# A recommender tower on one core: dense layers as whole 128-column matmuls, dense features joined by TensorE

## The chip, the cores and the metric

The program runs on one core of a Trainium2 chip. The metric is device time in microseconds (us), from one launch to its end, and less is better. TensorE (PE in the profile) multiplies matrices into PSUM, VectorE (DVE) and ScalarE (ACT) work on elements, GpSimd (POOL) issues the gathers here, and SyncE (SP) issues most loads. The profile lists TensorE's weight loads as an engine of their own, PEld, since they can run beside matmuls.

## What is computed

For each of 512 samples, 40 rows of 32 numbers are taken from 40 tables. Each of the 780 pairs of fields is joined by its own 32x32 matrix, 16 dense features are appended, and three layers follow, all in float32:

```python
e = jnp.stack([tbl_0[ids[:, 0]], ..., tbl_39[ids[:, 39]]], axis=1)
iidx, jidx = jnp.triu_indices(num_fields, k=1)
z = jnp.einsum('bpd,pde,bpe->bp', e[:, iidx, :], bilinear_matrices, e[:, jidx, :])
h = jnp.concatenate([z, dense_ctx], axis=1)
h = jnp.maximum(h @ W_top1 + b_top1, 0.0)     # 796 -> 512
h = jnp.maximum(h @ W_top2 + b_top2, 0.0)     # 512 -> 256
y = h @ W_top3                                # 256 -> 1
```

## The kernel before

The 40 fields form 10 groups of four, so one group's embeddings fill 128 partitions (4 x 32). Work on pairs is cut into 50 **units** (UNIT), each a pair of groups (t, u). A unit k has three steps on three places:

- TensorE multiplies group u by the unit's matrices into y_ps (L552). These are four matmuls that contract over 32 rows each and give 128 columns. They sit side by side in four row tiles of the array. The profile shows this form as 32*128, as eight records: a float32 matmul leaves two.
- VectorE multiplies y_ps by group t into prod (L455), in two halves. y_ps has three slots of a half each (Y_SLOTS), so the second half of unit k needs the first product of unit k-1 done (semaphore prod_done).
- TensorE adds prod over the 32 numbers of each field with a matrix of ones (sel) into z_ps (L567), two units later (LAG = 2). These are four matmuls that contract over 128 rows and give 32 columns each, in four column tiles; the form is 128*32.

Eight units fill one block of 128 rows of z. ScalarE copies a finished block from z_ps to z_t (L391) and signals z_out; seven blocks (BLOCKS) exist, the last with two units and the dense features. Block 6 is different: VectorE adds z_ps and the loaded dense_sb into z_t (L460) and signals z_last.

The first layer runs between the units as soon as blocks exist. AFTER["l1"] says after which unit each of its 20 steps stands; a step is one block of z_t by 128 columns of W_top1 into t_ps. ScalarE or VectorE takes a finished part to h1 (L374, L436). Block 5 is multiplied after the last units by late_blocks, block 6 after that, and the second layer behind it (8 steps). All of these go through by_columns, which cuts a 128-column step into four matmuls of 32 columns (L473), the form 128*32. The steps number 20 in the loop, 4 in late_blocks, 4 for block 6 and 8 in the second layer, 36 in all. The third layer (L589) uses full 128*128 weights.

Before the units, some tables are read by one-hot matmuls in bfloat16 (L521), with 24 warm-up matmuls of the form 128*128 ahead of them (L496). Nothing of this is touched. Each engine runs its own list in the order written; TensorE's list is schedule(). w1_sb and h1 lie in the memory of table and hot_id, so rows of the profile show the layers under those names.

Of the kernel before, what the change touches and what calls it, by code (L numbers as in the profile page):

```python
# [14 lines left out]
P = 128  # L15
# [150 lines left out]
    return what == "hot" and k in [picked(o) for o in range(HOTS)]  # L166


def bass_dlrm_tower(nc, ids, rows, hot_ids, numbers, negatives, hot_tables, dense, mats, w1, b1, w2, b2, w3, select, out):
    steps = schedule()  # L170

    fills = [s for s in steps if ends_bank(*s)]
# [27 lines left out]
    with ExitStack() as ctx:  # L200
# [6 lines left out]
        def sem(name):  # L207
            return ctx.enter_context(nc.semaphore(name))
# [11 lines left out]
        b1_sb = sb("b1_sb", [P, M1])  # L220
        b2_sb = sb("b2_sb", [P, M2])
        sel = sb("sel", [P, SEL_COLS + DIM])
        dense_sb = sb("dense_sb", [P, BATCH])
        hot_id = sb("hot_id", [P, HOTS, G * BATCH], I16)
        number = sb("number", [P, HOTS, MAX_ROWS])

# [54 lines left out]
        prod_done = sem("prod_done")  # L281
        sum_done = sem("sum_done")
        z_out = sem("z_out")
        z_last = sem("z_last")
        l1_done = sem("l1_done")
        l1_added = sem("l1_added")
        l1_out = sem("l1_out")
# [19 lines left out]
        @block.sync  # L307
        def _(sp):
            def load_mats(c):
                sp.dma_start(m_sb[:, MAT0[c]:MAT0[c + 1], :], mats[:, MAT0[c]:MAT0[c + 1], :]).then_inc(mats_in[c], 16)  # L310

            def load_hot_ids(o):
                sp.dma_start(hot_id[:, o, :], hot_ids[:, o, :]).then_inc(hot_id_in[o], 16)  # L313

            def load_tables(o):
                cols = slice(0, HOT_ROWS[o] * DIM)
                sp.dma_start(table[:, o, :, cols], hot_tables[:, o, :, cols]).then_inc(table_in[o], 16)

            sp.dma_start(ids_sb[:], ids).then_inc(ids_in, 16)  # L319
            load_hot_ids(0)  # L320
            load_tables(0)
            load_hot_ids(1)
            load_tables(1)
            load_mats(0)
            load_hot_ids(2)
            load_tables(2)
            for c in range(1, 4):
                load_mats(c)
            sp.dma_start(dense_sb[:], dense).then_inc(dense_in, 16)
            for o in range(3, HOTS):  # L330
                load_hot_ids(o)
                load_tables(o)
            for c in range(4, len(MAT_CHUNKS)):
                load_mats(c)
            sp.dma_start(b1_sb[:], b1).then_inc(head_in, 16)
            sp.dma_start(b2_sb[:], b2).then_inc(head_in, 16)
            sp.dma_start(w3_sb[:], w3).then_inc(head_in, 16)

            sp.wait_ge(hot_used, len(ROUND))
            sp.dma_start(w1_sb[:], w1).then_inc(w1_in, 16)  # L340
            sp.dma_start(w2_sb[:], w2).then_inc(head_in, 16)
            sp.wait_ge(y_out, 1)
            sp.dma_start(out.rearrange("(p bt) o -> p (bt o)", bt=BT), y[:]).then_inc(stored, 16)
            sp.wait_ge(stored, 16)

        @block.scalar
        def _(act):
# [3 lines left out]
            for what, k in steps:  # L351
                if what == "hot":
                    for j in [j for j in scalar_rounds if BY_SCALAR[j] == k]:
                        o, r = ROUND[j]
                        n = scalar_rounds.index(j)
                        act.wait_ge(hot_id_in[o], 16)
                        act.wait_ge(negative_in, 16)
                        if n >= ONES_RING:
                            act.wait_ge(hot_used, scalar_rounds[n - ONES_RING] + 1)
                        columns = ones(j).rearrange("p f b -> p (f b)")  # L360
                        nc.scalar.activation(columns, hot_id[:, o, :], ACT.Abs,  # L361
                                             bias=negative[:, n:n + 1]).then_inc(ones_half, 1)
                        act.wait_ge(ones_half, n + 1)
                        nc.scalar.activation(columns, columns, ACT.Relu, bias=negative[:, len(BY_SCALAR):],  # L364
                                             scale=-1.0).then_inc(ones_done, 1)
                if what == "hot" and ends_bank(what, k):
                    act.wait_ge(hot_used, k + 1)
                    nc.scalar.activation(xt[:, HOT_POS[ROUND[k][0]], :], t_ps[:], ACT.Copy).then_inc(t_out, 1)  # L368
                if what == "l1" and ends_bank(what, k) and L1_STEP[k][0] == 0:
                    m = L1_STEP[k][1]  # L370
                    if m == 0:
                        act.wait_ge(head_in, 16 * 4)
                    act.wait_ge(part_done, m + 1)
                    nc.scalar.activation(h1[:, m, :], t_ps[:], ACT.Identity, bias=b1_sb[:, m:m + 1]).then_inc(t_out, 1)  # L374
                if what == "mix":
                    g, n = divmod(k, len(MIX))
                    s, p0, p1, own = MIX[n]
                    if n == 0 and g >= 2 * MIX_RING:

                        act.wait_ge(prod_done, 2 * UNIT.index((g - 2 * MIX_RING, g - 2 * MIX_RING)) + 2)  # L380
                    if n == 0:
                        x_there(act, g)
                        x_there(act, g ^ 1)
                    if n in (1, 5):

                        act.wait_ge(mixed, k)
                    nc.scalar.activation(xt[p0:p1, mix_slot(g, s), :], xt[p0:p1, g if own else g ^ 1, :],  # L387
                                         ACT.Copy).then_inc(mixed, 1)
                if what == "z" and k < BLOCKS - 1:
                    act.wait_ge(sum_done, last_unit(k) + 1)  # L390
                    nc.scalar.activation(z_t[:, k, :], z_ps[:], ACT.Copy).then_inc(z_out, 1)  # L391
            for m in range(M1):
# [10 lines left out]
        def _(dve):  # L403
            nc.vector.memset(prod[:, 0, 0, :], 0.0).then_inc(cleared, 1)  # L404
            dve.wait_ge(number_in, 16)
            for what, k in vector_schedule():
# [30 lines left out]
                if what == "unit":  # L437
# [11 lines left out]
                    for half in range(2):  # L449
                        slot = (2 * k + half) % Y_SLOTS  # L450
                        dve.wait_ge(y_done, 2 * k + half + 1)
                        if half == 0 and k >= PROD_UNITS:
# [2 lines left out]
                        nc.vector.tensor_tensor(prod[:, k % PROD_UNITS, 2 * half:2 * half + 2, :],  # L455
                                                y_ps[:, 2 * slot:2 * slot + 2, :], partners[half],
                                                ALU.mult).then_inc(prod_done, 1)
            dve.wait_ge(dense_in, 16)
            dve.wait_ge(sum_done, UNITS)
            nc.vector.tensor_tensor(z_t[:, BLOCKS - 1, :], z_ps[:], dense_sb[:], ALU.add).then_inc(z_last, 1)  # L460
            dve.wait_ge(joined, M1 * (len(PARTS) - 1))
            for m in range(M1):
                dve.wait_ge(l1_done, m + 1)
# [3 lines left out]
        def _(pe):  # L467
            chunks_seen = 0

            def by_columns(bank, weights, columns, start, stop):  # L470

                for q in range(G):
                    last = nc.tensor.matmul(bank[q * DIM:(q + 1) * DIM, :], weights[:, q * DIM:(q + 1) * DIM], columns,  # L473
                                            start=start, stop=stop, skip_group_check=True)
                return last

            def late_blocks(parts):
                for m in parts:

                    pe.wait_ge(prod_done, LATE_READ[m])  # L480
                    for b in range(LATE_BLOCK, BLOCKS - 1):
                        pe.wait_ge(z_out, b + 1)
                        by_columns(y_ps[:, LATE_BANK[m], :], w1_sb[:, b, m * P:(m + 1) * P], z_t[:, b, :],
                                   b == LATE_BLOCK, False)

            def fill(count, start):

# [9 lines left out]
            for what, k in steps:  # L497
# [27 lines left out]
                if what == "l1":  # L525
                    i, m, b = L1_STEP[k]
                    first, end = PARTS[i]
                    if i == 0 and m == 0 and b == first:
                        pe.wait_ge(w1_in, 16)
                    if b == first:  # L530
                        bank_free(pe, "l1", k + end - first - 1)
                    pe.wait_ge(z_out, b + 1)
                    last = by_columns(t_ps[:], w1_sb[:, b, m * P:(m + 1) * P], z_t[:, b, :],
                                      b == first, b == end - 1)
                    if b == end - 1:
                        last.then_inc(part_done, 1)
                if what == "unit":
# [18 lines left out]
                if what == "sum":  # L556
# [3 lines left out]
                        pe.wait_ge(sel_in, 16)  # L560
                    if r == 0 and b >= 1:
                        pe.wait_ge(z_out, b)
                    pe.wait_ge(prod_done, 2 * k + 2)
                    window = sel[:, SEL_COLS - G * r:SEL_COLS - G * r + DIM]
                    for s in range(G):
# [4 lines left out]
                    if k == UNITS - 2:  # L570
                        late_blocks((0, 1))
            late_blocks((2, 3))
            pe.wait_ge(z_last, 1)
            for m in range(M1):
                by_columns(y_ps[:, LATE_BANK[m], :], w1_sb[:, BLOCKS - 1, m * P:(m + 1) * P],
                           z_t[:, BLOCKS - 1, :], False, True).then_inc(l1_done, 1)
            for m in range(M1):
                pe.wait_ge(l1_out, m + 1)
                for c in range(M2):
                    last = by_columns(y_ps[:, L2_BANK[c], :], w2_sb[:, m, c * P:(c + 1) * P], h1[:, m, :],  # L580
                                      m == 0, m == M1 - 1)
                    if m == M1 - 1:
                        last.then_inc(l2_done, 1)

# [91 lines left out]
```

## Time and profile before

| what | value |
|---|---|
| median of 3 runs | 188.87 us (188.59 to 189.0) |
| the profiled execution | 189.0 us, of which the span is 187.2 us |
| PE busy | 182.4 us, 97% of the span |
| DVE busy | 157.6 us, 84% |
| ACT busy | 66.0 us, 35% |
| POOL busy | 95.6 us, 51% |

The 1.8 us between the time and the span lie around the traced instructions. Matmul ends in the trace are modelled, each record running past the start of the next, so the distance from one start to the next tells more than the length of a record.

### The profile page before, as it was taken

The page shows a single profiled execution, that of the slowest core. Times are in us where ns is not written, and L with a number is a line of the kernel's source. Part 1 is how long each engine was busy: PE and PEld are TensorE (multiplying, and loading weights), DVE is VectorE, ACT ScalarE, POOL GpSimd, SP SyncE. Part 2 cuts the span into 40 slices and gives each one's busy share as a digit, 9 for nine tenths or more (in the row PEclk, how much of TensorE's full clock was granted, in tenths as well). Part 3 has the DMA queues.
Part 4 walks back from the last instruction along what each step waited for, and adds up shares of the span by engine and source line. Part 5 has one row for each costly group of instructions (what it writes and reads, how often), then busy time and mean ns, then how long its engine had stood idle before and what let it go on. Part 6 is the DMA issues. An engine that isn't in the chain of part 4 may idle for free.

```text
span 187.2 us, 3703 instructions
## 1 busy us (share of the span) xinstructions
PE 182.4 (97%) x1590; PEld 57.6 (31%) x1590; DVE 157.6 (84%) x156; ACT 66.0 (35%) x90; POOL 95.6 (51%) x101
## 2 busy tenths in 40 slices
PE   6999999999999999999999999999999999999995
PEld 2334434333332222323322222222232323222333
DVE  1699999999999999999999769888899889882500
ACT  0799473999005750010025650020095200010503
POOL 3878787777787777777777777772000000000000
PEclk9999999999999999999999999999999999999999
DMA  5999930011006701100100000000000000000000
GB/s 146 374 382 410 417 80 14 11 14 21 11 14 218 316 14 14 16 12 14 17 12 13 14 18 12 13 18 7 0 0 4 2 0 4 0 0 4 0 0 0
DMA packets 7888, 12.32 MB, mean 66 GB/s; under 512 B 2880, under 2 KB 5824, under 8 KB 7744
## 3 DMA queue, kind: packets, MB, share of 16 engines
q1 hardware_dynamic: 4368, 10.46, 15.0%
q0 software_dynamic: 3072, 1.58, 5.0%
q8 instruction: 12, 0.20, 0.4%
q10 hardware_dynamic: 432, 0.05, 0.2%
q14 instruction: 4, 0.03, 0.1%
HBM read 12.08 MB, written 0.00 MB: 65 GB/s over the span
## 4 chain that ended last, share of the span: by engine, by line
PE 87%; DVE 5%; DMA 3%; ACT 2%; issue 1%; SPq 0%
PE y_ps L552 33%; PE z_ps L567 26%; PE t_ps L473 9%; PE t_ps L521 9%; PE y_ps L473 7%; DMA table<-hot_tables 3%; DVE hot L415 2%; PE z_ps L489 2%; DVE low L426 1%; DVE rest L424 1%; ACT z_t L364 1%; ACT z_t L361 1%; PE t_ps L589 1%; SPq L313 0%; SPq L319 0%
## 5 line engine op out<-in xcount | busy, mean ns | idle before, releaser
L455 DVE TENSOR_TENSOR prod<-y_ps,xt 128x1024 f32<-128x1024 f32 x100 | 115.7, 1216 | 8.0 <-PE y_ps L552 7.6
L303 POOL DMA_INDIRECT x_rows<-rows,row x96 | 95.0, 990 | 29.2 <-issue 28.9
L552 PE MATMUL y_ps<-xt,m_sb 32*128 32x512 f32 x400 | 65.1, 640 | 0.0
L567 PE MATMUL z_ps<-prod,sel 128*32 128x512 f32 x400 | 53.2, 604 | 0.0
L387 ACT ACTIVATE xt<-xt 128x512 f32<-128x512 f32 (+2 forms) x60 | 36.7, 626 | 29.7 <-DVE xt L431 28.4
L552 PEld LDWEIGHTS y_ps<-xt,m_sb 32*128 32x128 f32 x400 | 22.5, 182 | 40.6 <-issue 29.4
L415 DVE TENSOR_SCALAR hot<-hot_id,number 128x2048 bf16<-128x2048 int16 x32 | 22.3, 752 | 4.4 <-DMA hot_id<-hot_ids 4.4
L391 ACT ACTIVATE z_t<-z_ps 128x512 f32<-128x512 f32 x6 | 3.6, 597 | 48.2 <-PE z_ps L567 48.2
L473 PE MATMUL t_ps<-z_t,table 128*32 128x512 f32 x160 | 20.5, 593 | 0.0
L567 PEld LDWEIGHTS z_ps<-prod,sel 128*32 128x32 f32 x400 | 8.0, 108 | 37.8 <-issue 24.1
L521 PE MATMUL t_ps<-hot,table 128*32 128x512 bf16 x128 | 13.4, 384 | 1.0 <-DVE low L426 0.8
L521 PE MATMUL t_ps<-hot,rest 128*32 128x512 bf16 x128 | 13.3, 379 | 0.0
L521 PE MATMUL t_ps<-hot,low 128*32 128x512 bf16 x128 | 13.3, 379 | 0.0
L496 PE MATMUL y_ps<-prod 128*128 128x512 bf16 x24 | 7.5, 488 | 1.5 <-DVE prod L404 1.5
L473 PEld LDWEIGHTS t_ps<-z_t,table 128*32 128x32 f32 x160 | 5.1, 110 | 12.1 <-issue 11.1
L368 ACT ACTIVATE xt<-t_ps 128x512 f32<-128x512 f32 x4 | 2.4, 597 | 16.9 <-PE t_ps L521 16.9
L364 ACT ACTIVATE z_t<-z_t,negative 128x2048 bf16<-128x2048 bf16 x4 | 8.0, 2002 | 0.1
L361 ACT ACTIVATE z_t<-hot_id,negative 128x2048 bf16<-128x2048 int16 x4 | 8.0, 1994 | 0.0
L473 PE MATMUL y_ps<-z_t,table 128*32 128x512 f32 x64 | 7.2, 592 | 0.0
L489 PE MATMUL z_ps<-hot_id,sel 128*32 128x512 bf16 x30 | 7.1, 379 | 0.0
L473 PE MATMUL y_ps<-hot_id,w_sb 128*32 128x512 f32 x64 | 7.0, 592 | 0.0
L521 PEld LDWEIGHTS t_ps<-hot,table 128*32 128x32 bf16 x128 | 3.9, 95 | 8.7 <-DVE hot L415 4.3
(31 smaller groups left out, 58.1 us busy)
## 6 DMA issues: line engine op xcount, KB each, us to landing
hot_id<-hot_ids SPq DMA_DIRECT2D x4, 512.0 KB, 7.3
table<-w SPq DMA_DIRECT2D x1, 1792.0 KB, 7.6
x_rows<-rows,row POOLq DMA_INDIRECT x96, 2.3
table<-hot_tables SPq DMA_DIRECT2D x2, 640.0 KB, 11.8
table<-hot_tables SPq DMA_DIRECT2D x2, 512.0 KB, 6.6
m_sb<-mats SPq DMA_DIRECT2D x2, 512.0 KB, 14.0
m_sb<-mats SPq DMA_DIRECT2D x2, 384.0 KB, 12.3
m_sb<-mats SPq DMA_DIRECT2D x1, 640.0 KB
```

The lines of the kernel that those rows point to most:

```text
L303: pool.indirect_dma_start(out=x_rows[:, g, c, :], out_offset=None, in_=rows, in_offset=bass.IndirectOffsetOnAxis(ap=row[:, n:n + 1], axis= ...
L361: nc.scalar.activation(columns, hot_id[:, o, :], ACT.Abs, bias=negative[:, n:n + 1]).then_inc(ones_half, 1)
L364: nc.scalar.activation(columns, columns, ACT.Relu, bias=negative[:, len(BY_SCALAR):], scale=-1.0).then_inc(ones_done, 1)
L387: nc.scalar.activation(xt[p0:p1, mix_slot(g, s), :], xt[p0:p1, g if own else g ^ 1, :], ACT.Copy).then_inc(mixed, 1)
L415: nc.vector.tensor_scalar(ones(k).rearrange("p f b -> p (f b)"), hot_id[:, o, :], number[:, o, r:r + 1], None, ALU.is_equal).then_inc(hot_ ...
L455: nc.vector.tensor_tensor(prod[:, k % PROD_UNITS, 2 * half:2 * half + 2, :], y_ps[:, 2 * slot:2 * slot + 2, :], partners[half], ALU.mult). ...
L473: last = nc.tensor.matmul(bank[q * DIM:(q + 1) * DIM, :], weights[:, q * DIM:(q + 1) * DIM], columns, start=start, stop=stop, skip_group_c ...
L489: nc.tensor.matmul(z_ps[0:DIM, :], sel[:, 0:SEL_COLS].bitcast(BF16)[:, 0:DIM], hot_id[:, 1, 0:BATCH].bitcast(BF16), start=start, stop=star ...
L496: nc.tensor.matmul(y_ps[:, 0, :], zeros[:, BATCH:BATCH + P], zeros[:, 0:BATCH], start=True, stop=True)
L521: last = nc.tensor.matmul(t_ps[f * DIM:(f + 1) * DIM, :], pieces[piece][:, f, :], ones(k)[:, f, :], start=(r == 0 and piece == 0), stop=(r ...
L552: last = nc.tensor.matmul(y_ps[:, 2 * slot + place % 2, :], m_sb[rows, k, :], xt[rows, u, :], start=True, stop=True)
L567: last = nc.tensor.matmul(z_ps[s * DIM:(s + 1) * DIM, :], window, prod[:, k % PROD_UNITS, place, :], start=first, stop=(k == last_unit(b)) ...
```

## The change

Two things change. First, by_columns is gone: each of its 36 steps is one matmul with 128 columns of weights (form 128*128) in place of four with 32. Second, the dense features enter z_ps through TensorE: dense_sb shrinks from 128 to 16 partitions, a small matrix dense_to is loaded, and four matmuls (16 rows, 32 columns each) write the dense features into z_ps ahead of the first sum of block 6. ScalarE then copies block 6 as it does the others, VectorE's addition is gone, and TensorE waits for z_out in place of z_last.

```diff
-        dense_sb = sb("dense_sb", [P, BATCH])
+        dense_sb = sb("dense_sb", [DENSE, BATCH])
+        dense_to = sb("dense_to", [DENSE, G, DIM])
...
             sp.dma_start(dense_sb[:], dense).then_inc(dense_in, 16)
+            sp.dma_start(dense_to[:], dense_sel).then_inc(dense_in, 16)
...
-                if what == "z" and k < BLOCKS - 1:
+                if what == "z":
                     act.wait_ge(sum_done, last_unit(k) + 1)
                     nc.scalar.activation(z_t[:, k, :], z_ps[:], ACT.Copy).then_inc(z_out, 1)
...
-            dve.wait_ge(dense_in, 16)
-            dve.wait_ge(sum_done, UNITS)
-            nc.vector.tensor_tensor(z_t[:, BLOCKS - 1, :], z_ps[:], dense_sb[:], ALU.add).then_inc(z_last, 1)
...
-            def by_columns(bank, weights, columns, start, stop):
-
-                for q in range(G):
-                    last = nc.tensor.matmul(bank[q * DIM:(q + 1) * DIM, :], weights[:, q * DIM:(q + 1) * DIM], columns,
-                                            start=start, stop=stop, skip_group_check=True)
-                return last
...
-                        by_columns(y_ps[:, LATE_BANK[m], :], w1_sb[:, b, m * P:(m + 1) * P], z_t[:, b, :],
-                                   b == LATE_BLOCK, False)
+                        nc.tensor.matmul(y_ps[:, LATE_BANK[m], :], w1_sb[:, b, m * P:(m + 1) * P], z_t[:, b, :],
+                                         start=(b == LATE_BLOCK), stop=False, skip_group_check=True)
...
-                    last = by_columns(t_ps[:], w1_sb[:, b, m * P:(m + 1) * P], z_t[:, b, :],
-                                      b == first, b == end - 1)
+                    last = nc.tensor.matmul(t_ps[:], w1_sb[:, b, m * P:(m + 1) * P], z_t[:, b, :],
+                                            start=(b == first), stop=(b == end - 1), skip_group_check=True)
...
+                    if b == BLOCKS - 1 and r == 0:
+
+                        pe.wait_ge(dense_in, 32)
+                        for s in range(G):
+                            nc.tensor.matmul(z_ps[s * DIM:(s + 1) * DIM, :], dense_to[:, s, :], dense_sb[:],
+                                             start=True, stop=False, skip_group_check=True)
+                        first = False
                     pe.wait_ge(prod_done, 2 * k + 2)
...
-            pe.wait_ge(z_last, 1)
+            pe.wait_ge(z_out, BLOCKS)
```

Block 6's steps and the second layer change in the same way as late_blocks.

TensorE's list in the middle of the run, about units 44 to 46: y_ps rows are units, z_ps rows are sums, t_ps rows are steps of the first layer. Before:

```order
L473 MATMUL t_ps<-z_t,table 32x512 x4
L552 MATMUL y_ps<-xt,m_sb 128x512 x4
L567 MATMUL z_ps<-prod,sel 32x512 x4
L473 MATMUL t_ps<-z_t,table 32x512 x4
L552 MATMUL y_ps<-xt,m_sb 128x512 x4
L567 MATMUL z_ps<-prod,sel 32x512 x4
L552 MATMUL y_ps<-xt,m_sb 128x512 x4
```

and in the changed kernel:

```order
L524 MATMUL t_ps<-z_t,table 128x512
L543 MATMUL y_ps<-xt,m_sb 128x512 x4
L565 MATMUL z_ps<-prod,sel 32x512 x4
L524 MATMUL t_ps<-z_t,table 128x512
L543 MATMUL y_ps<-xt,m_sb 128x512 x4
L565 MATMUL z_ps<-prod,sel 32x512 x4
L543 MATMUL y_ps<-xt,m_sb 128x512 x4
```

The order is the same; each t_ps step is one matmul of 128 columns where four of 32 stood.

TensorE's list at its end, from the last step in the loop on. Before:

```order
L473 MATMUL t_ps<-z_t,table 32x512 x4
L567 MATMUL z_ps<-prod,sel 32x512 x4
L473 MATMUL y_ps<-z_t,table 32x512 x8
L567 MATMUL z_ps<-prod,sel 32x512 x4
L473 MATMUL y_ps<-z_t,table 32x512 x24
L473 MATMUL y_ps<-hot_id,w2_sb 32x512 x32
L589 MATMUL t_ps<-w3_sb,hot_id 128x1 x8
```

and in the changed kernel:

```order
L524 MATMUL t_ps<-z_t,table 128x512
L558 MATMUL z_ps<-dense_sb,dense_to 32x512 x4
L565 MATMUL z_ps<-prod,sel 32x512 x4
L474 MATMUL y_ps<-z_t,table 128x512 x2
L565 MATMUL z_ps<-prod,sel 32x512 x4
L474 MATMUL y_ps<-z_t,table 128x512 x2
L573 MATMUL y_ps<-z_t,table 128x512 x4
L579 MATMUL y_ps<-hot_id,w2_sb 128x512 x8
L588 MATMUL t_ps<-w3_sb,hot_id 128x1 x8
```

The four dense matmuls are new, and stand between the last loop step and the sum of unit 48.

## Rows read from the trace of the kernel before

**Rows 1.** The page: busy time, share and instructions of each engine; the granted clock.
```profile
PE 182.4 (97%) x1590; PEld 57.6 (31%) x1590; DVE 157.6 (84%) x156; ACT 66.0 (35%) x90; POOL 95.6 (51%) x101
...
PEclk9999999999999999999999999999999999999999
```

**Rows 2.** The chain that ended last, share of the span by engine.
```profile
PE 87%; DVE 5%; DMA 3%; ACT 2%; issue 1%; SPq 0%
```

**Rows 3.** That chain in order of time: start us, us, what.
```profile
124.25 0.99 PE z_ps L567 x8
125.24 0.86 PE t_ps L473 x8
126.10 1.07 PE y_ps L552 x8
127.17 1.00 PE z_ps L567 x8
128.17 1.45 PE y_ps L552 x8
...
171.18 12.02 PE y_ps L473 x112
183.19 0.04 issue
```

**Rows 4.** Timeline of PE, two loop steps apart: start us, us, engine line op.
```profile
124.18 1.06 PE L567 MATMUL z_ps<-prod,sel 128*32 128x512 f32 x8
125.06 1.04 PE L473 MATMUL t_ps<-z_t,table 128*32 128x512 f32 x8
126.03 1.14 PE L552 MATMUL y_ps<-xt,m_sb 32*128 32x512 f32 x8
127.10 1.07 PE L567 MATMUL z_ps<-prod,sel 128*32 128x512 f32 x8
```

**Rows 5.** Timeline of DVE around the same units.
```profile
124.28 2.35 DVE L455 TENSOR_TENSOR prod<-y_ps,xt 128x1024 f32<-128x1024 f32 x2 [0.57 <-PE y_ps L552]
127.21 4.62 DVE L455 TENSOR_TENSOR prod<-y_ps,xt 128x1024 f32<-128x1024 f32 x4 [0.57 <-PE y_ps L552]
132.57 2.35 DVE L455 TENSOR_TENSOR prod<-y_ps,xt 128x1024 f32<-128x1024 f32 x2 [0.75 <-PE y_ps L552]
```

**Rows 6.** Groups by line and form: busy us, mean ns.
```profile
L473 PE MATMUL t_ps<-z_t,table 128*32 128x512 f32 x160 | 20.5, 593 | 0.0
L552 PEld LDWEIGHTS y_ps<-xt,m_sb 32*128 32x128 f32 x400 | 22.5, 182 | 40.6 <-issue 29.4 <-DVE prod L455 10.6
L567 PEld LDWEIGHTS z_ps<-prod,sel 128*32 128x32 f32 x400 | 8.0, 108 | 37.8 <-issue 24.1 <-DVE prod L455 10.6 <-ACT z_t L391 3.0
L589 PEld LDWEIGHTS t_ps<-w_sb,hot_id 128*128 128x128 f32 x16 | 1.9, 191 | 0.9 <-issue 0.9
```

**Rows 7.** Timeline of PE, bfloat16: full array, then column tiles.
```profile
6.21 2.75 PE L496 MATMUL y_ps<-prod 128*128 128x512 bf16 x12
...
17.05 0.39 PE L521 MATMUL t_ps<-hot,rest 128*32 128x512 bf16 x4
17.27 0.39 PE L521 MATMUL t_ps<-hot,low 128*32 128x512 bf16 x4
```

**Rows 8.** Timeline of PE, DVE and ACT at the end.
```profile
166.64 1.04 PE L473 MATMUL t_ps<-z_t,table 128*32 128x512 f32 x8
166.64 0.13 PEld L473 LDWEIGHTS t_ps<-z_t,table 128*32 128x32 f32 x4 [0.30 <-issue]
166.89 0.60 ACT L391 ACTIVATE z_t<-z_ps 128x512 f32<-128x512 f32 x1 [20.80 <-PE z_ps L567]
...
167.54 1.06 PE L567 MATMUL z_ps<-prod,sel 128*32 128x512 f32 x8
...
171.31 0.69 DVE L460 TENSOR_TENSOR z_t<-z_ps,dense_sb 128x512 f32<-128x512 f32 x1 [2.34 <-PE z_ps L567]
```

**Rows 9.** Timeline of SyncE's issues from 7.2 us on.
```profile
7.22 0.47 SPq L329 DMA_DIRECT2D dense_sb<-dense  x1
7.73 0.44 SPq L313 DMA_DIRECT2D hot_id<-hot_ids  x1
```

More of the change, by code:

```diff
@@ L166, in ends_bank, with bass_dlrm_tower @@
     return what == "hot" and k in [picked(o) for o in range(HOTS)]
-def bass_dlrm_tower(nc, ids, rows, hot_ids, numbers, negatives, hot_tables, dense, mats, w1, b1, w2, b2, w3, select, out):
+def bass_dlrm_tower(nc, ids, rows, hot_ids, numbers, negatives, hot_tables, dense, mats, w1, b1, w2, b2, w3, select, dense_sel, out):
     steps = schedule()
@@ L283, in bass_dlrm_tower @@
         z_out = sem("z_out")
-        z_last = sem("z_last")
         l1_done = sem("l1_done")
@@ L572, in _ @@
             late_blocks((2, 3))
-            pe.wait_ge(z_last, 1)
+            pe.wait_ge(z_out, BLOCKS)
             for m in range(M1):
-                by_columns(y_ps[:, LATE_BANK[m], :], w1_sb[:, BLOCKS - 1, m * P:(m + 1) * P],
-                           z_t[:, BLOCKS - 1, :], False, True).then_inc(l1_done, 1)
+                nc.tensor.matmul(y_ps[:, LATE_BANK[m], :], w1_sb[:, BLOCKS - 1, m * P:(m + 1) * P],
+                                 z_t[:, BLOCKS - 1, :], start=False, stop=True,
+                                 skip_group_check=True).then_inc(l1_done, 1)
             for m in range(M1):
@@ L579, in _ @@
                 for c in range(M2):
-                    last = by_columns(y_ps[:, L2_BANK[c], :], w2_sb[:, m, c * P:(c + 1) * P], h1[:, m, :],
-                                      m == 0, m == M1 - 1)
+                    last = nc.tensor.matmul(y_ps[:, L2_BANK[c], :], w2_sb[:, m, c * P:(c + 1) * P], h1[:, m, :],
+                                            start=(m == 0), stop=(m == M1 - 1), skip_group_check=True)
                     if m == M1 - 1:
@@ L619 @@
                 w1[b, DIM * s + G * r + jj] = w_top1[pair_index(min(i, j), max(i, j))]
-    dense = np.zeros((P, BATCH), a["dense_ctx"].dtype)
+    dense_sel = np.zeros((DENSE, G, DIM), np.float32)
     for q in range(DENSE):
         w1[BLOCKS - 1, DIM * (q // G) + DIM - G + q % G] = w_top1[FIELDS * (FIELDS - 1) // 2 + q]
-        dense[DIM * (q // G) + DIM - G + q % G] = a["dense_ctx"][:, q].reshape(P, BT).T.reshape(BATCH)
+        dense_sel[q, q // G, DIM - G + q % G] = 1.0
     select = np.zeros((P, SEL_COLS + DIM), np.float32)
@@ L658 @@
         "hot_tables": hot_tables.reshape(P, HOTS, G, MAX_ROWS * DIM),
-        "dense": dense,
+        "dense": a["dense_ctx"].reshape(P, BT, DENSE).transpose(2, 1, 0).reshape(DENSE, BATCH),
         "mats": mats.reshape(P, UNITS, P),
@@ L666 @@
         "select": select,
+        "dense_sel": dense_sel,
     }
```

## The prediction, made before the changed kernel was run

> **What bounds the kernel now.** I read the page first: PE is busy for 97% of the span, at full granted clock (2.4 GHz) in every slice [rows 1]. Then the chain that ended last: 87% of it is PE, no other engine above 5% [rows 2]. So a microsecond of TensorE time counts, if it lies where TensorE is waited for. That has to be read stage by stage, since VectorE is busy for 84% too. In the chain in order of time [rows 3] a unit with a first-layer step behind it takes 0.99 (sum) + 0.86 (step) + 1.07 (y_ps) = 2.92 us on PE. A unit without one takes 1.00 + 1.45 = 2.45 us, and there y_ps is 0.38 us longer, because its second half waits for a product. VectorE needs 2.35 us for a unit's two products [rows 5]. So units without a step are VectorE's, units with one are TensorE's. The VectorE rows show it: after each step VectorE sat idle for 0.57 or 0.75 us, waiting for y_ps. After the unit without a step (the four products from 127.21) it also starves again as soon as a step follows. A unit's products begin only when its y_ps is there, and the wait of the next y_ps counts from those products. So the waits of the units without a step move along with whatever came before them and cushion nothing.
>
> **What a change of form costs, from the rows.** TensorE's matmuls have three forms here: 32*128 (y_ps), 128*32 (sums and all layer steps) and, in the new steps, 128*128. I take distances between starts [rows 4]. A step of eight records with its own form behind it costs 12.02 / 14 = 0.859 us (the 112 records of the chain are 14 steps, [rows 3]). From the sum's start to the step's, both 128*32, there are 0.88 us. From the step to y_ps (128*32 to 32*128) there are 0.97, and from y_ps to the sum (32*128 to 128*32) 1.07. I read these as 0.859 of streaming, plus about 0.11 wherever the next matmul has another form, plus the first weight load, which has nothing to run beside after such a change: 0.02 for 32 columns and 0.10 for 128 (0.88 - 0.86 and 1.07 - 0.86 - 0.11). The mean loads are 108 ns for 128*32, 182 for 32*128 and 191 for 128*128 [rows 6], and 128*128 is thus nearest to 32*128. So I take 0.11 + 0.10 = 0.21, rounded up to 0.22, for a change into 128*128, and 0.11 + 0.02 = 0.13, taken as 0.14 (1.00 - 0.86 in the chain), for one into 128*32. No row here goes from a 128*32 matmul straight into a 128*128 one without waiting for data. Bounds for that change are 0.12 (the pause alone, the load hidden) and 0.30 (the pause and a whole load of 0.19).
>
> **The layer steps, streaming.** One matmul of 128 columns replaces four of 32 that run beside each other. Does it stream faster or slower? In bfloat16 the trace has both. Twelve full-array matmuls lie in 2.75 us, of which about 0.38 is the modelled tail of the last, so they start (2.75 - 0.38) / 11 = 0.215 us apart. The sets of four column tiles start 17.27 - 17.05 = 0.22 us apart [rows 7]. Four times 0.215 is 0.86, a float32 step as it is now. So I put the streaming of the 36 steps at no change, and the weight load between the two records of a step (0.19) under the 0.43 us that one record streams. TensorE issues three quarters fewer instructions for these steps. That is worth nothing if the distances above are pure streaming.
>
> The Trainium skill, "TensorEngine Tiling (Array Packing)", section "Instruction Overhead", says that every matmul carries an overhead of about 60 cycles on trn2. By that, an estimate from the page is 25 ns for each record at 2.4 GHz, and 6 fewer records in each of 36 steps would give 5.4 us back. The distance of 0.859 us against four times 0.215 speaks against it here.
>
> **The layer steps in the loop.** All sums and layer steps are 128*32 now, so going from a sum to a step is free; only the step from there into y_ps pays. In the changed kernel the step is a third form. The 20 loop steps stand in 18 places (two places hold two), each behind a sum. Each place gains one change into 128*128: 18 x 0.22 = 4.0 us. The change out of it, into y_ps, replaces the one from 128*32, which I put at the same 0.21, so zero net. All of this lies where VectorE waits for y_ps, as shown above, except at the first two places (after units 18 and 24). There VectorE runs without a gap, and about 0.1 us of each may be hidden. I subtract 0.2 for them: 3.8 us. Two waits of TensorE for a ScalarE copy of z (the second step after unit 41, and the one below) shrink as TensorE comes later, by under 0.1 together.
>
> **The end of the list.** Before, everything from the last loop step to the second layer is 128*32 without a change of form. Now the order is step, dense, sum 48, two late steps, sum 49, and then late, block 6 and second layer. The dense matmuls have 16 rows and 32 columns, another form than all the rest, and four of them in four column tiles stream like any set of four: 0.86 us on TensorE, with nothing to hide them. Sum 48 starts at 167.54, just after the copy of block 5 ended at 166.89 + 0.60 = 167.49 [rows 8], so about 0.03 to 0.05 us of waiting is given back. The added changes of form are into dense 0.14, into sum 48 0.14, into the late steps 0.22, into sum 49 0.14, into the late steps again 0.22. Sum: 0.86 + 0.42 + 0.44 = 1.72, less 0.05, about 1.7 us.
>
> **What costs nothing.** VectorE's addition (0.69 us from 171.31) becomes a ScalarE copy of 0.60 us [rows 8]. Both lie under the two late steps, which run for 2 x 0.859 us from about 171.0; the addition was there at 172.0, with some 0.7 us to spare, and now TensorE's cover is longer. If it were gone the copy would cost 0.6. The ReLUs ahead of the second layer have their slack from the same steps. The second matrix adds one SyncE issue of about 0.45 us, as its neighbours take [rows 9]. It delays hot ids and tables of the fourth hot group, issued at 7.7 us and first needed by one-hot rounds that start well after 30 us. dense_sb shrinks by seven eighths, which gives DMA time back in the same place. TensorE's new wait for both loads comes at about 170 us. At the third layer the form was 128*128 already, but its weights are h2, which ScalarE has to make first, so nothing is gained.
>
> **Sum.** 3.8 + 1.7 = 5.5 us on the profiled time of 189.0 gives 194.5. The median of the runs is 0.13 us below that, so I forecast 194.4 us. With the bounds 0.12 and 0.30 for the 20 changes into 128*128, the sum is 20 x 0.12 + 0.86 + 0.42 - 0.25 = 3.4 or 20 x 0.30 + 1.03 = 7.0 us: 192.3 to 195.9, and 196.5 if the dense matmuls cost 0.6 more than an ordinary set.
>
> **Rivals.**
> 1. Exchange. The change between full array and row tiles is free, as both use all 128 columns of the array, so the step's exit no longer costs 0.21 in 17 places (the 18th leads to the dense matmuls): 5.5 - 3.6 = 1.9, 190.8 us. For it: the rows never show this pair. Against it: every pair of different forms in float32 and bfloat16 that the trace has shows the pause.
> 2. Faster than before. Neither entry nor exit of a full-array step costs anything, since one tile that covers the array might take its weights while narrow ones still stream. Then the loop gains 17 x 0.21 = 3.6 and the end pays only 0.86 + 3 x 0.14 = 1.28: 189.0 - 3.6 + 1.3 = 186.7, at the median 186.6 us. It decides at the entry cost of a step: net gain begins where entry costs under (3.6 - 1.3) / 20 = 0.12 us while the exit is free. For it: 128 columns out of 128 rows is the plain form of the array. Against it: leaving 128*32 costs 0.11 us today in every case.
> 3. Records do cost. Four narrow loads take 0.13 us in the timeline against about 0.11 for one [rows 6, 8], so three further records may cost 0.02 us per set. 36 steps x 2 x 0.02 = 1.4 us would come back: 193.0 us. The skill's rule above is this rival with a larger price; by the page's figure alone it would end near 189.
> 4. Loads not hidden. If full-array float32 weights can't load beside a running full-array matmul, each of the 72 records pays about 0.12 us, of which 20 are counted: 52 x 0.12 = 6.2 more, 200.6 us. Against it: the bfloat16 warm-up of the same form has loads and still 0.215 us per matmul.
>
> **How the numbers follow.** Forecast with its bounds 0.74; rival 1 0.08; rival 2 0.05; rival 3 0.05; rival 4 0.04; something else, spread, 0.04. The range is 190.6 to 196.5: the forecast's bounds, with rivals 1 and 3, hold about 0.85 of it in principle, which leaves room for what I don't see. A measurement of this kernel tells about 0.2% from no change. Only rival 2 and a part of the rest is faster, 0.06; 0.02 for no difference; 0.92 slower.
>
> **What would show it.** The layer's step should have two records in place of eight, 0.43 us apart. The distance from a sum's start to the next step's should be 1.07 to 1.1 us, not 0.88; from the step to y_ps 0.97 as now (0.86 would be rivals 1 or 2). In the last stretch 14 steps should still take 12.0 us; 11.7 would be rival 3, 13.5 or more rival 4. VectorE's idle times behind steps should grow from 0.57 and 0.75 to about 0.8 and 1.0 us, and the dense matmuls with their two changes should add 1.1 us between the last loop step and sum 48. I am wrong if VectorE turns out to have hidden the delays (then its idle times don't grow), or if the full-array form streams at another rate than four narrow ones in float32.

## The result, and the profile after

The changed kernel takes 194.18 us (median of 4 runs, 193.82 to 194.23) against 188.81 (4 runs): a ratio of 1.0274, 95% interval 1.0262 to 1.0287. The forecast was 194.4 us. The ratio takes in 15 more runs of the changed kernel: all 19 lie between 193.71 and 194.29, with a median of 193.95, 5.1 us above 188.81. The profiled execution of the changed kernel took 193.82 us with a span of 192.0; the other three had spans near 192.4, so the profile shows slightly less than the difference between 194.18 and 188.81.

The page of the changed kernel, for rows 1 and 2:

```profile
PE 187.2 (97%) x1382; PEld 60.1 (31%) x1382; DVE 157.1 (82%) x155; ACT 66.6 (35%) x91; POOL 95.3 (50%) x101
...
PE 88%; DVE 5%; DMA 3%; ACT 2%; issue 1%; SPq 0%
```

TensorE lost 208 records, and its busy time still grew by 4.8 us. The chain in order of time of the changed kernel (start us, us, what), for rows 3:

```profile
122.49 1.00 PE z_ps L565 x8
123.49 1.06 PE t_ps L524 x2
124.54 1.07 PE y_ps L543 x8
...
169.89 1.06 PE t_ps L524 x2
170.95 0.99 PE z_ps L558 x8
171.94 1.00 PE z_ps L565 x8
172.93 1.92 PE y_ps L474 x4
174.85 0.99 PE z_ps L565 x8
175.84 1.92 PE y_ps L474 x4
177.76 3.43 PE y_ps L573 x8
181.19 6.87 PE y_ps L579 x16
188.06 0.01 issue
```

A first-layer step takes 1.06 us where it took 0.86; sum and y_ps around it are as before. In the second part the dense matmuls stand on the path with 0.99. There a change into the full array shows as 0.20 more than the 1.72 that two steps took, and a change out of it as 0.13 more than the 0.86 of a sum.

To keep the start of the program out of it, where runs differ by some tenths, I take from here on the distance from the first loop step to the third layer's start in each chain. It is 183.24 - 82.36 = 100.88 us before and 188.07 - 82.14 = 105.93 after, 5.05 more. Of that, 16 single steps give 0.20 each, the two pairs 0.19 (1.91 for 1.72) and 0.13 (1.91 for 1.78), 3.52 in all. The end gives 0.99 (dense), 0.08 (sum 48: 1.00 for 0.92), 0.20, 0.13 and 0.20, 1.60 in all. That adds up to 5.12; the 0.07 over 5.05 is no more than the rounding of some eighty rows can make.

VectorE's timeline in the changed kernel, for rows 5:

```profile
125.65 2.36 DVE L456 TENSOR_TENSOR prod<-y_ps,xt 128x1024 f32<-128x1024 f32 x2 [0.77 <-PE y_ps L543]
128.77 4.62 DVE L456 TENSOR_TENSOR prod<-y_ps,xt 128x1024 f32<-128x1024 f32 x4 [0.77 <-PE y_ps L543]
134.33 2.36 DVE L456 TENSOR_TENSOR prod<-y_ps,xt 128x1024 f32<-128x1024 f32 x2 [0.94 <-PE y_ps L543]
```

The idle times of 0.57 and 0.75 us became 0.77 and 0.94: VectorE passes on each 0.20 and hides none.

### The profile page after: what moved, and what is told of

Same layout as the page of the kernel before. It is cut to its first block, busy times and chain, and to the rows that moved or that the text cites. A ratio compares the mean times of both kernels' runs of the same rounds, so it can differ in the third digit from the quotient of the medians.

```text
span 192.0 us, 3287 instructions
## 1 busy us (share of the span) xinstructions
PE 187.2 (97%) x1382; PEld 60.1 (31%) x1382; DVE 157.1 (82%) x155; ACT 66.6 (35%) x91; POOL 95.3 (50%) x101
## 4 chain that ended last, share of the span: by engine, by line
PE 88%; DVE 5%; DMA 3%; ACT 2%; issue 1%; SPq 0%
PE y_ps L543 32%; PE z_ps L565 26%; PE t_ps L524 11%; PE t_ps L512 8%; PE y_ps L579 4%; DMA table<-hot_tables 3%; DVE hot L416 2%; PE y_ps L474 2%; PE z_ps L480 2%; PE y_ps L573 2%; DVE low L427 1%; DVE rest L425 1%; ACT z_t L365 1%; ACT z_t L362 1%; PE t_ps L588 1%
## 5 line engine op out<-in xcount | busy, mean ns | idle before, releaser
L392 ACT ACTIVATE z_t<-z_ps 128x512 f32<-128x512 f32 x7 | 4.2, 597 | 55.4 <-PE z_ps L565 55.4
L524 PE MATMUL t_ps<-z_t,table 128*128 128x512 f32 x40 | 22.0, 639 | 0.0
L524 PEld LDWEIGHTS t_ps<-z_t,table 128*128 128x128 f32 x40 | 6.1, 188 | 16.1 <-issue 15.6
L462 DVE TENSOR_TENSOR hot_id<-y_ps,hot_id 128x512 f32<-128x512 f32 x4 | 2.8, 692 | 7.1 <-PE y_ps L573 7.0
L579 PE MATMUL y_ps<-hot_id,w_sb 128*128 128x512 f32 x16 | 7.0, 592 | 0.0
```

The lines of the kernel that those rows point to most:

```text
L524: last = nc.tensor.matmul(t_ps[:], w1_sb[:, b, m * P:(m + 1) * P], z_t[:, b, :], start=(b == first), stop=(b == end - 1), skip_group_check ...
L579: last = nc.tensor.matmul(y_ps[:, L2_BANK[c], :], w2_sb[:, m, c * P:(c + 1) * P], h1[:, m, :], start=(m == 0), stop=(m == M1 - 1), skip_gr ...
```

## The experiments

Each is the kernel before with one edit, timed against it in the same session.

### Only the loop steps as full-array matmuls

```diff
-                    last = by_columns(t_ps[:], w1_sb[:, b, m * P:(m + 1) * P], z_t[:, b, :],
-                                      b == first, b == end - 1)
+                    last = nc.tensor.matmul(t_ps[:], w1_sb[:, b, m * P:(m + 1) * P], z_t[:, b, :],
+                                            start=(b == first), stop=(b == end - 1), skip_group_check=True)
```

> Only the 20 first-layer steps in the loop become full-array matmuls; the steps behind the last units, the second layer and the dense features stay as before. Theory (each of the 18 places pays one change of form, 0.20 us by the trace of the changed kernel, all of it on the path): 18 x 0.20 = 3.6 us, so 192.4 us. Rival A (the loop is cushioned by VectorE's units and the end of the list costs most): under 2 us, below 190.8. Rival B (the cost goes by step, since a full-array weight load is not hidden): 20 steps at 0.2 or more, 192.8 or above, and two steps in one place at 2.1 us where the theory has 1.9.

Measured: 192.64 us, ratio 1.0205 (1.0181 to 1.0228), 3.8 us more than the 188.82 of its session. From first step to third layer it is 104.45 us, 3.57 more; 0.08 of that is sum 48, which now follows another form. Each single step is 1.05 or 1.06 in the chain, and each of the two pairs 1.91 or 1.92: the second step of a place costs 0.86. So the cost goes by place and not by step, and rivals A and B fall. The total alone would hardly have refuted rival B, whose 192.8 us is close; the pairs do.

### Only the steps behind the last units

```diff
-                        by_columns(y_ps[:, LATE_BANK[m], :], w1_sb[:, b, m * P:(m + 1) * P], z_t[:, b, :],
-                                   b == LATE_BLOCK, False)
+                        nc.tensor.matmul(y_ps[:, LATE_BANK[m], :], w1_sb[:, b, m * P:(m + 1) * P], z_t[:, b, :],
+                                         start=(b == LATE_BLOCK), stop=False, skip_group_check=True)
```

and the same for block 6 and the second layer.

> Only the 16 steps behind the last units (late, block 6, second layer) become full-array matmuls. Theory: three added changes of form, two into the full array at 0.20 and one back into column tiles at 0.14, so 0.5 us and 189.3 us; the 14 steps at the end still take 12.0 us plus 0.2. Rival B (loads of full-array weights not hidden): 32 records at 0.1 us, 3 us, 192 us. Rival C (fewer records save time): at or below 188.8 us.

Measured: 189.60 us, ratio 1.0053 (1.0028 to 1.0078), 0.8 us more. The chain of this kernel:

```profile
168.47 1.91 PE y_ps L483 x4
170.38 1.00 PE z_ps L567 x8
171.38 1.91 PE y_ps L483 x4
173.29 3.43 PE y_ps L575 x8
176.73 6.87 PE y_ps L581 x16
```

The last 14 steps take 1.91 + 3.43 + 6.87 = 12.21 us against 12.02 [rows 3]: one entry of 0.19, then the same rate with 28 records as with 112. From first step to third layer it is 101.39, 0.51 more, as expected. The runs' difference of 0.8 has an interval of 0.53 to 1.47 us, so 0.51 lies at its lower edge. Rivals B and C fall by the rate in the chain: loads are hidden, and fewer records save nothing. This is also what became of the rule from the Trainium skill, "TensorEngine Tiling (Array Packing)", section "Instruction Overhead": four column tiles that run beside each other show no such overhead here, 0.859 us a step in either form.

### Only the dense features through TensorE, with 16 rows and with 128

The first run has the change's own edit for the dense features on the kernel before. The second pads them with zeros up to 128 rows:

```diff
-        dense_sb = sb("dense_sb", [DENSE, BATCH])
-        dense_to = sb("dense_to", [DENSE, G, DIM])
+        dense_sb = sb("dense_sb", [P, BATCH])
+        dense_to = sb("dense_to", [P, G, DIM])
```

> Only the dense features move to TensorE (four matmuls of 16 rows and 32 columns ahead of sum 48, ScalarE copies block 6, VectorE's addition is gone); all layers stay in column tiles. Theory: 0.86 for the set plus a change of form on both sides (0.14 each), less some 0.05 of waiting that it fills: 1.1 us, 189.9 us. Rival D (the end gains from ScalarE's copy in place of VectorE's addition, since that was waited for): below 189.5 us.

> As the run with 16 dense rows, but the dense features and their selecting matrix are padded with zeros to 128 rows, so the four matmuls have the form of the sums and layer steps beside them. Theory: the set alone, 0.86 us less 0.05, no change of form: 189.6 us, and 0.2 to 0.3 us under the run with 16 rows. Rival E (16 rows instead of 128 make the set itself cheaper or dearer, forms have no part in it): no difference of 0.2 to 0.3 in the distances between starts, or one of the other sign.

Measured: 190.04 us (ratio 1.0056, 1.0037 to 1.0075) with 16 rows and 189.73 us (1.0053, 1.0033 to 1.0073) with 128, against 188.82. The times alone can't tell the two apart. The timelines can. With 16 rows:

```profile
166.65 1.04 PE L471 MATMUL t_ps<-z_t,table 128*32 128x512 f32 x8
167.62 1.06 PE L564 MATMUL z_ps<-dense_sb,dense_to 16*32 16x512 f32 x8
168.61 1.06 PE L571 MATMUL z_ps<-prod,sel 128*32 128x512 f32 x8
```

With 128 rows:

```profile
166.22 1.04 PE L471 MATMUL t_ps<-z_t,table 128*32 128x512 f32 x8
167.12 1.07 PE L564 MATMUL z_ps<-dense_sb,dense_to 128*32 128x512 f32 x8
168.00 1.04 PE L571 MATMUL z_ps<-prod,sel 128*32 128x512 f32 x8
```

From layer step to sum there are 1.96 us with the form of its own and 1.78 with the neighbours' form. An eighth of the rows makes the set no cheaper; its form makes it dearer by 0.18, slightly less than the 0.2 to 0.3 expected. From first step to third layer the two have 101.94 and 101.74 us, 1.06 and 0.86 more than before. In both, the set's streaming of 0.86 is on the path, and ScalarE's shorter copy gives nothing back, since nobody waited for VectorE's addition. Rivals D and E fall.

### Two column tiles of 64

```diff
-                    last = by_columns(t_ps[:], w1_sb[:, b, m * P:(m + 1) * P], z_t[:, b, :],
-                                      b == first, b == end - 1)
+                    for q in range(2):
+                        last = nc.tensor.matmul(t_ps[64 * q:64 * q + 64, :],
+                                                w1_sb[:, b, m * P + 64 * q:m * P + 64 * q + 64], z_t[:, b, :],
+                                                start=(b == first), stop=(b == end - 1), skip_group_check=True)
```

> Each of the 20 loop steps becomes two matmuls of 64 columns (two column tiles) in place of four of 32; all else as before. Theory (a change of form costs a pause of 0.11 us plus the first load at its columns): a load of 64 columns lies between 0.02 (32) and 0.10 (128), so 0.05: 18 x 0.16 = 2.9 us, 191.7 us, and 1.02 us per step in the chain. Rival F (only the width of the load counts, no pause): 18 x 0.03 = 0.5, 189.3. Rival G (only the full 128-column form pauses; a column-tiled form of any width runs on): 188.9.

Measured: 191.56 us, ratio 1.0141 (1.012 to 1.0163), 2.7 us more. The chain of this kernel:

```profile
164.98 1.00 PE z_ps L569 x8
165.98 1.01 PE t_ps L534 x4
166.99 1.07 PE y_ps L554 x8
```

A step costs 0.15 us more than in tiles of 32, between nothing (32, the neighbours' form) and 0.20 (128). From first step to third layer it is 103.60 us, 2.72 more, which is 18 times 0.15. The timeline of PE splits the 0.15:

```profile
122.05 1.07 PE L569 MATMUL z_ps<-prod,sel 128*32 128x512 f32 x8
123.04 1.08 PE L534 MATMUL t_ps<-z_t,table 128*64 128x512 f32 x4
124.05 1.14 PE L554 MATMUL y_ps<-xt,m_sb 32*128 32x512 f32 x8
```

From the sum's start to the step's there are 0.99 us where there were 0.88 [rows 4]. The run with full-array steps has 0.99 there too (122.70 to 123.69). So this pause of 0.11 comes with any foreign form, column-tiled or not. From the step's start to y_ps's there are 1.01 us, against 0.97 with tiles of 32 and 1.06 with the full array. This part, 0.04 and 0.09, grows with the columns of the first load. Rivals F and G fall. The Trainium skill, "TensorEngine Tiling (Array Packing)", section "Key Properties", says that a change of tiling mode drains TensorE. The runs agree in that every change of form has a pause, of 0.11 us here; what fills the pause they don't show.

### Steps grouped in 8 places

```diff
-    "l1": [18, 24, 26, 27, 28, 28, 31, 32, 33, 34, 36, 37, 41, 41, 43, 44, 46, 47, 48, 49],
+    "l1": [26, 26, 26, 29, 29, 29, 33, 33, 33, 37, 37, 37, 41, 41, 44, 44, 47, 47, 49, 49],
```

> Column tiles as before, but the 20 loop steps stand in 8 places (four of three steps, four of two) and not in 18. No change of form is added or removed. Theory: VectorE starves longer in a place of several steps and the units between are bound by VectorE, so some of TensorE's time is lost to waits: 1 to 3 us slower than before, about 190.8 us. It is the base of the next run.

> The 8 places of the run with grouped steps, with full-array matmuls in the loop. Theory (cost per place): 8 x 0.20 = 1.6 us over the grouped run in column tiles. Rival B (cost per step, loads not hidden): 20 x 0.20 = 4.0 us over it.

Measured: 193.23 us in column tiles (ratio 1.0232, 1.0209 to 1.0254) and 195.16 with full-array steps (1.0326, 1.0304 to 1.0348). From the first step behind unit 26 to the third layer the two chains have 85.77 and 87.40 us, 1.63 apart: 8 x 0.20. The medians differ by 1.9, far from the 4.0 of rival B. The number of places sets the price.

The grouping itself cost 4.4 us, more than the 1 to 3 I expected. VectorE's timeline in the grouped kernel with column tiles:

```profile
105.37 6.88 DVE L455 TENSOR_TENSOR prod<-y_ps,xt 128x1024 f32<-128x1024 f32 x6 [2.46 <-PE y_ps L552]
114.89 4.62 DVE L455 TENSOR_TENSOR prod<-y_ps,xt 128x1024 f32<-128x1024 f32 x4 [2.63 <-ACT xt L387]
```

VectorE starves for 2.5 us at a place of three steps and can't work ahead for it. The next two units are bound by it, and the second place waits for ScalarE's copies as well. There is a second cause, and by the chain it is the larger one:

```profile
120.55 2.01 PE y_ps L552 x8
```

In three units TensorE waits here for VectorE, which has just spent 0.70 us on a transpose. In the kernel before, a layer step stood ahead of y_ps in each of them and filled that wait, and y_ps took 1.15, 1.16 and 1.07 us there. That is 2.65 of the 4.57 us by which all y_ps rows in this stretch grew. So with full-array steps grouping saves 10 places, 2.0 us, and loses 4.4 by such waits.

### The pairs split

```diff
-    "l1": [18, 24, 26, 27, 28, 28, 31, 32, 33, 34, 36, 37, 41, 41, 43, 44, 46, 47, 48, 49],
+    "l1": [18, 24, 26, 27, 28, 29, 31, 32, 33, 34, 36, 37, 40, 41, 43, 44, 46, 47, 48, 49],
```

> Column tiles as before; the two places that hold two steps (after units 28 and 41) are split, so one step moves behind unit 29 and one in front, behind unit 40, where TensorE waits for VectorE. Theory: each split fills 0.2 to 0.4 us of waiting, 0.5 us in all: 188.3 us, faster than both kernels. Rival: the waits come back at the next unit, no difference.

Measured: 189.39 us, ratio 1.0021 (1.001 to 1.0032): slower, not faster. Its chain shows why:

```profile
142.03 0.86 PE t_ps L473 x8
142.89 1.07 PE y_ps L552 x8
143.96 1.04 PE z_ps L567 x8
145.00 0.02 issue
145.03 0.61 ACT z_t L391
145.63 0.04 issue
145.68 1.06 PE t_ps L473 x8
```

The step behind unit 41 reads block 4, which ScalarE copies from z_ps just then. In the pair, the first step had covered that copy; alone it waits 0.7 us. From first step to third layer the chain has 101.48 us, 0.60 more. The other split, behind units 28 and 29, brought almost nothing: from its first step to the step behind unit 31 there are 8.46 us against 8.49, since the wait came back in the y_ps behind it (1.61 us for 1.45). There the rival was right. So I gave the copy a unit of cover, in two variants: the pair at 41, 41 becomes 40, 42 or 39, 42, and all else is as in the kernel before.

> Column tiles as before; only the pair of steps after unit 41 is split: one step behind unit 40, the other behind unit 42, so that the copy of block 4 has a whole unit to cover it (with the second step behind unit 41 the trace showed TensorE waiting 0.7 us for that copy). Theory: the 0.7 us go and the step behind unit 40 fills waits of 0.2 us: 188.5 us. Rival (the filled waits come back, or VectorE's join stands in the way): 188.8 or above.

> As the run with steps behind units 40 and 42, the first of them one unit earlier, behind unit 39. Theory: the wait it fills is 0.4 us rather than 0.2: 188.4 us. Rival: no difference from the other split.

Measured: 188.58 us for 40, 42, ratio 0.998 (0.9962 to 0.9998). From first step to third layer it is 100.59 us, 0.29 less than before. That is the only version here that beats both kernels, by 0.2%, with an interval that just leaves out no difference. For 39, 42 it was 191.28 us, ratio 1.0119 (1.0087 to 1.0151), a clear miss. The timeline of PE in that kernel, and two windows of it (us, PE busy, PEld busy, DVE busy, ACT busy, POOL busy, granted clock, DMA share, GB/s):

```profile
140.71 1.07 PE L473 MATMUL t_ps<-z_t,table 128*32 128x512 f32 x8 [1.82 <-ACT hot_id L374]
141.71 1.62 PE L552 MATMUL y_ps<-xt,m_sb 32*128 32x512 f32 x8
143.25 1.94 PE L567 MATMUL z_ps<-prod,sel 128*32 128x512 f32 x8
```

```profile
138.00:145.20 7.20, 5.38 (x36) 0.76 (x28) 3.92 (x4) 3.61 (x7) 0.00 (x0) 0.79 0.01 2
143.30:145.20 1.90, 1.90 (x14) 0.24 (x12) 1.81 (x2) 0.00 (x0) 0.00 (x0) 0.50 0.00 0
```

And the timeline of ScalarE:

```profile
135.65 4.43 ACT L387 ACTIVATE xt<-xt 128x512 f32<-128x512 f32 x7 [11.73 <-DVE xt L431]
139.99 0.67 ACT L374 ACTIVATE hot_id<-t_ps,b_sb 128x512 f32<-128x512 f32 x1
```

The step needs t_ps, and the copy that frees t_ps stands on ScalarE behind seven copies of embeddings (4.43 us) that had waited for VectorE's transpose. TensorE stood for 1.82 us. In this profile the granted clock then fell: from 143.3 to 145.2 us it was 0.50 (1.2 GHz), and a sum took 1.86 us in the chain where it takes 1.00. Not every run has this fall. Three of the six took 190.28 to 190.60 us with a mean clock of 0.997 or 0.998, and three, the profiled one among them, 191.95 to 192.10 with 0.990. So the median lies between two groups: the stop alone costs some 1.5 us, and the low clock 1.6 more. One of the 17 runs of the kernel before has such a mean too (190.74 us, 0.990). Why the fall comes in only some of the runs stays open.

## Why the prediction was right

- **What bounds the kernel.** Right. Loop delays reached the end one for one; VectorE's idle times grew by 0.20 and 0.19, as forecast.
- **Price of a change into the full array.** Predicted 0.22, measured 0.20 in the chain (0.11 pause and some 0.09 of load). The bounds 0.12 and 0.30 held. Where it shows was wrong. I expected 1.07 to 1.10 us from the sum's start to the step's and 0.97 from there to y_ps. The changed kernel's timeline has 1.00 and 1.05:

```profile
122.42 1.07 PE L565 MATMUL z_ps<-prod,sel 128*32 128x512 f32 x8
123.42 1.13 PE L524 MATMUL t_ps<-z_t,table 128*128 128x512 f32 x2
124.47 1.14 PE L543 MATMUL y_ps<-xt,m_sb 32*128 32x512 f32 x8
```

The first matmul's record starts with its load, so the exposed part of the load lies inside the step, as rows 4 already had it for y_ps (1.07 to the next). The sum of both was 0.02 too high.
- **18 places in the loop, less 0.2 hidden.** Predicted 3.8, measured 3.52 in the full change and 3.57 alone. The 0.2 that VectorE was to hide at the first two places was a miss: from the first place to the second there were 96.77 - 82.36 = 14.41 us before and 96.75 - 82.14 = 14.61 after, the whole 0.20, and 5.36 and 5.56 from the second to the third. The y_ps behind the place lost its wait (1.15 to 1.07 us), but the next one got it back (1.36 to 1.45). The price was too high by 0.02 in each place, 0.36 in all, and this deduction too large by 0.2; the two errors partly cancelled, which was luck. The 3.57 alone holds the 0.08 of sum 48, so the two runs agree.
- **Streaming at the same rate.** Right: 0.859 per step in either form, weight loads hidden. Rivals 3 and 4 are refuted by the last 14 steps.
- **Exit into row tiles.** Right at zero net. In the chain a change of form counts with the matmul that it leads to, so a free exit (rivals 1 and 2) would have left y_ps behind a step near 0.86. It has 1.07 as before.
- **The end.** Predicted 1.7, measured 1.60: 0.99 for dense with its entry (1.00), 0.08 for sum 48 (0.14 less 0.05), 0.20, 0.13 and 0.20 (0.22, 0.14, 0.22).
- **What costs nothing.** The copy of block 6 ran at 175.91 to 176.51 and was needed at 177.6. The extra load on SyncE shows in no wait. The set with 128 rows and the one with 16 agree that the end gains nothing from the lost addition.
- **The sum.** 5.5 us predicted, 5.05 measured between fixed points of the traces, and 5.1 between the medians with all 19 runs of the changed kernel. The four runs of the first comparison lie a little higher, at 194.18 us; that they come within about 0.2 of the forecast is partly chance, since on the path the forecast was 0.45 too high. The three parts alone gave 3.57 + 0.51 + (101.94 - 100.88 = 1.06) = 5.14. Of that, 0.08 is counted twice, since in the full change the last loop step leads to the dense matmuls and not to sum 48, so the parts add up. By the medians they are 3.8, 0.8 and 1.2, 5.8, with intervals wide enough for the gap.

## What to carry to other kernels

On an engine that alternates between kinds of matmul, count the changes of form, not only the work: here each cost 0.11 us plus a part for the width of the first weight load, and 20 added entries into the full array cost 4 of the 5 us. A matmul that fits the whole array may still be cheaper cut into the tiles that its neighbours use, since tiles side by side streamed at the same rate. And before filling a wait with work, look at what frees its buffer and makes its input: the same step one unit earlier turned a gain of 0.3 us into a loss of 1.4 to 3.3.

## What the runs showed that I had not expected

- A set of four column tiles with 16 rows is a form of its own. Padding it with zeros to 128 rows took 0.18 us off the path at the cost of a larger load.
- Copies queued on ScalarE for later work decided when PSUM came free for TensorE, 1.82 us late. In half of the runs a lower clock behind that stop cost almost as much again: in the profile y_ps took 1.55 and the sum 1.86 us in the chain, against the 1.07 and 1.00 that they take behind a step elsewhere, 1.3 us more.
- A layer step of 0.86 us that stands where TensorE would wait for VectorE's transpose is almost free. Moving such steps away was the larger part of what grouping lost.
